# Setup, expert changes and the end of the expert stage of a four-layer kernel rearranged

### What does this kernel compute?

```python
def layer0(x, expert, Wi, bi, Wo, bo, gamma, beta):     # Wi[expert]: 256x1024, Wo[expert]: 1024x256
    h = gelu(x @ Wi[expert] + bi[expert])
    r = h @ Wo[expert] + bo[expert] + x
    return layernorm(r, 1e-12) * gamma[expert] + beta[expert]

def layer1(src, mask, timestep, bias, W_ada, b_ada, ...):
    emb = silu(sin_emb(timestep)) @ W_ada + b_ada        # one row of 512 for each sample
    scale, shift = split(emb, 2)
    x = layernorm(src) * (1 + scale) + shift
    q, k, v = heads(x @ Wq + bq), heads(x @ Wk + bk), heads(x @ Wv + bv)   # 16 heads of 16
    p = softmax(where(mask, -inf, q @ k.T / 4 + bias))
    x = x + (p @ v) @ Wo + bo
    return x + gelu2(layernorm(x) * g2 + beta2 @ W1 + b1) @ W2 + b2

def layer2(x, safety, U, V, ...):
    basis = gram_schmidt(U) @ gram_schmidt(V).T
    strength = sigmoid(gate(mean(x))) * sigmoid(safety)
    return x + strength * ((x @ basis @ basis.T[:, :32]) @ resp_w.T + resp_b + safety_bias)

def layer3(x, condition, ...):                           # condition 0, 1 or 2 picks the small MLP
    return layernorm(x + mlp[condition](x)) * gamma + beta
```

### What does the change do?

- The routing for experts and classes is done in one pass over tiles of double width; the source rows are kept as bytes and read as one word for each tile. The constants and the first expert's weights are loaded by ScalarE's queue.
- TensorE runs four matmuls of 128x512 on constants, which nothing reads, before it turns the first tile.
- The mask is loaded in 32 pieces, one with each piece of the attention weights, instead of as a whole in the setup. In the tile loop of SyncE the store now stands ahead of the piece.
- The embedding (its sine and SiLU, matmul, bias, store to DRAM) moves from the setup to behind the last expert tile, and the boundary fills of the class layer go behind the table loads.
- At a change of expert, ScalarE casts the next weights right behind the last tile of the loop before, the first two ahead of reading the bounds. In each tile VectorE's selection of a row (`gs_select`) moves from the tile's start to behind the second split.
- Behind the last expert tile, gain and offset run on VectorE, and so does the modulation of attention tile 0; four small operations on biases go from GpSimd's setup to that place.

```diff
@@ sync (SyncE)
-            sp.dma_start(cst[:, :], const).then_inc(s["const_in"], 16)
...
-            def a_next(g):
-                src = slots(sp, src_i, 0, g * QS + QS, B - 1)
+            def a_next(g):
+                src = sources(sp, g + 1)
...
-            for b2 in range(2):
-                sp.dma_start(mask8[b2 * S:(b2 + 1) * S, :, :],
-                             inp["mask_Bx1xSxS_bk0"].rearrange("(n b) o q k -> b q (n o) k", b=2)[b2])\
-                    .then_inc(s["mask_in"], 16)
-
-            sp.wait_ge(s["emb_done"], 1)
-            sp.dma_start(emb_dram, emb).then_inc(s["emb_out"], 16)
...
             def piece_in(g):
...
+                sp.wait_ge(s["mask_in"], g * 32)
+                for b2 in range(2):
+                    sp.dma_start(mask8[b2 * S:(b2 + 1) * S, bass.ds(n * PAIRS, PAIRS), :],
+                                 inp["mask_Bx1xSxS_bk0"][bass.ds(n * QS, QS)].rearrange("(a b) o q k -> b q (a o) k", b=2)[b2])\
+                        .then_inc(s["mask_in"], 16)
...
                 with sp.Fori(g0, g1) as g:
+                    a_store(g)
                     piece_in(g + 1)
-                    a_store(g)
                     a_next(g + 1)
 
             sp.wait_ge(s["route_ready"], 3)
+            fill_c()
+            sp.wait_ge(s["wrap_ready"], 1)
             piece_in(0)
             a_next(0)
...
             n_a = total(sp, 0)
+            sp.wait_ge(s["emb_done"], 1)
+            sp.dma_start(emb_dram, emb).then_inc(s["emb_out"], 16)
             a_store(n_a)
@@ tensor (TensorE)
-            route(1)
-            pe.wait_ge(s["route_ready"], 2)
+            pe.wait_ge(s["turned"], 4)
+            for c in range(4):
+                pe.matmul(bank(7), ident, cst[:, 0:512], start=True, stop=True)
             a_turn(0)
-
-
-            pe.wait_ge(s["setup_act"], 3)
-            for c in range(KC):
-                last = pe.matmul(bank(6), wrap[:, c, :], w_ada[:, c, :], start=(c == 0), stop=(c == KC - 1))
-            last.then_inc(s["setup_ps"], 1)
+            pe.wait_ge(s["route_ready"], 3)
...
+            pe.wait_ge(s["setup_act"], 3)
+            pe.wait_ge(s["ada_w_in"], 32)
+            for c in range(KC):
+                last = pe.matmul(bank(4), wrap[:, c, :], w_ada[:, c, :], start=(c == 0), stop=(c == KC - 1))
+            last.then_inc(s["setup_ps"], 1)
             pe.wait_ge(s["gs_done"], 1)
@@ scalar (ScalarE)
+            act.dma_start(cst[:, :], const).then_inc(s["const_in"], 16)
+            act.wait_ge(s["time_in"], 16)
+            act.dma_start(stage[:, 0, :].rearrange("p (k n) -> p k n", k=KC),
+                          inp["L0_cond_Wi"][0].rearrange("(k p) n -> p k n", p=P)).then_inc(s["a_w_in"], 16)
+            act.dma_start(stage[:, 1, :].rearrange("p (k n) -> p k n", k=FC),
+                          inp["L0_cond_Wo"][0].rearrange("(k p) n -> p k n", p=P)).then_inc(s["a_wo_in"], 16)
+
+            def cast_weight(e, n, first):
+                act.wait_ge(s["a_w_in" if n < 2 else "a_wo_in"], e * 16 + 16)
+                if n == 2 and first is not None:
+                    act.wait_ge(s["a_fc2"], first)
+                hi, _, staged = w_piece(n)
+                act.activation(hi, staged, ACT.Copy).then_inc(s["a_w_hi" if n < 2 else "a_w_mid"], 1)
...
-            with act.Fori(0, E) as e:
+            def a_tiles(e):
                 g0, g1 = bounds(act, 0, e)
-                act.wait_ge(s["a_w_in"], e * 32 + 32)
-                for n in range(4):
-                    if n == 2:
-                        act.wait_ge(s["a_fc2"], g0)
-                    hi, _, staged = w_piece(n)
-                    act.activation(hi, staged, ACT.Copy).then_inc(s["a_w_hi" if n < 2 else "a_w_mid"], 1)
                 with act.Fori(g0, g1) as g:
...
+            with act.Fori(0, E - 1) as e:
+                a_tiles(e)
+                cast_weight(e + 1, 0, None)
+                cast_weight(e + 1, 1, None)
+                act.wait_ge(s["const_in"], 16)
+                g0, _ = bounds(act, 0, e + 1)
+                cast_weight(e + 1, 2, g0)
+                cast_weight(e + 1, 3, g0)
+            a_tiles(E - 1)
+            act.wait_ge(s["wrap_ready"], 1)
+            act.activation(wrap, wrap, ACT.Sin).then_inc(s["setup_act"], 1)
+            act.wait_ge(s["setup_act"], 2)
+            act.activation(wrap, wrap, ACT.Silu).then_inc(s["setup_act"], 1)
             n_a = total(act, 0)
             normalise_out("a", n_a, n_a * 16)
 
 
-            act.wait_ge(s["b_w_lo"], n_a)
-            act.wait_ge(s["b_w_in"], n_a * 16 + 16)
-            act.wait_ge(s["emb_out"], 16)
-            load_ada(act, 0)
             first = slots(act, slot_i, 0, 2, A_SLOTS - 1, 2)
...
             load_quad(act, [n + QS for n in first], l0_out, s["b_x_in"], 2)
+            act.wait_ge(s["emb_out"], 16)
+            load_ada(act, 0)
             act.wait_ge(s["a_w_lo"], 2 * E)
             load_bias(act, 0)
@@ vector (VectorE)
             def a_tile(g):
-                dve.wait_ge(s["gs_step"], g + 1)
-                gs_select(g)
                 finish("a", g, xb[:, :, :], 1e-12)
...
                     if j == 1:
+                        dve.wait_ge(s["gs_step"], g + 1)
+                        gs_select(g)
                         dve.wait_ge(s["gs_high"], g + 1)
                         low(uvt_l[:, :], uvt, uvt_h[:, :]).then_inc(s["gs_low"], 1)
...
             finish("a", n_a, xb[:, :, :], 1e-12)
-            dve.wait_ge(s["emb_out"], 16)
...
+            dve.wait_ge(s["setup_ps"], 4)
+            then(dve.tensor_tensor(emb, bank(4), b_ada, ALU.add))
+            dve.tensor_scalar(emb[:, 0:D], emb[:, 0:D], 1.0, None, ALU.add).then_inc(s["emb_done"], 1)
+            dve.wait_ge(s["a_norm"], n_a + 1)
+            dve.tensor_tensor(yout[:, :, :], yout[:, :, :], erows[:, 1, E - 1:E, :].to_broadcast([P, PAIRS, D]), ALU.mult)\
+                .then_inc(s["a_gain"], 1)
+            dve.wait_ge(s["a_gain"], n_a + 1)
+            dve.tensor_tensor(yout[:, :, :], yout[:, :, :], erows[:, 2, E - 1:E, :].to_broadcast([P, PAIRS, D]), ALU.add)\
+                .then_inc(s["a_y"], 1)
...
                 normalise(xm, xin, mv1, rstd1).then_inc(s["b_norm"], 1)
+                if isinstance(i, int) and i == 0:
+                    dve.wait_ge(s["b_norm"], 1)
+                    dve.wait_ge(s["b_ada_in"], 16 * QS)
+                    dve.tensor_tensor(xm[:, :, :], xm[:, :, :], ada[:, :, 0:D], ALU.mult).then_inc(s["b_scaled"], 1)
+                    dve.wait_ge(s["b_scaled"], 1)
+                    dve.tensor_tensor(xm[:, :, :], xm[:, :, :], ada[:, :, D:2 * D], ALU.add).then_inc(s["b_xm"], 1)
+                    dve.wait_ge(s["m_hi_ready"], 1)
+                    dve.tensor_tensor(m_lo[:, :, :], ps[:, 3, :].rearrange("p (c n) -> p c n", c=KC),
+                                      m_hi[:, :, :].bitcast(F32), ALU.subtract).then_inc(s["m_ready"], 1)
```

More of the change, by code:

```diff
@@ L300, in build @@
         junk = xm[0:2 * R, 1, :]
-        qv = ht[0:R, 0, :]
-        c_t = ht[0:R, 1, :]
+        qv = stage[0:R, 1, 0:D]
+        c_t = stage[0:R, 1, D:2 * D]
         basis_t = xm
@@ L374, in slots, with sources @@
                     for j in range(count)]
+        def sources(eng, g):
+            src_word = src_bytes[:, :].bitcast(I32)
+            word = eng.value_load(src_word[0:1, bass.ds(g, 1)])
+            return [nc.s_assert_within(eng.compute_val((word >> (8 * q)) & 255), 0, B - 1,
+                                       skip_runtime_bounds_check_because="each byte is a sample's number")
+                    for q in range(QS)]
         def load_quad(eng, src, of, sem_in, at=0):
@@ L593, in _ @@
             pe.wait_ge(s["const_in"], 16)
-            pe.wait_ge(s["idx_in"], 48)
-            pe.transpose(ps[:, 7, 0:COLS_W], cols_in[:, :], ident[0:COLS_W, 0:COLS_W]).then_inc(s["setup_ps"], 1)
[L599 to L613, removed]
+            pe.wait_ge(s["routed"], 1)
+            hot = onehot[:, :, :].rearrange("p w e -> p (w e)")
+            pe.matmul(ps[:, 0, 0:2 * E], k("before"), hot, start=True, stop=True)
+            pe.matmul(ps[:, 1, 0:2 * E], k("ones"), hot, start=True, stop=True).then_inc(s["routed_ps"], 1)
+            for which in range(2):
+                pe.wait_ge(s["routed"], 2 + which)
+                pe.matmul(ps[0:1, (2, 1)[which], 0:A_SLOTS], k("sample"), placed[:, which, :], start=True, stop=True)\
+                    .then_inc(s["routed_ps"], 1)
+            for which in range(2):
+                last = pe.matmul(ps[0:1, 6, which * B:(which + 1) * B], slot_of[:, which:which + 1], ident,
+                                 start=True, stop=True)
+            last.then_inc(s["routed_ps"], 1)
+            pe.wait_ge(s["cols_here"], 16)
+            pe.transpose(ps[:, 7, 0:COLS_W], cols_in[:, :], ident[0:COLS_W, 0:COLS_W]).then_inc(s["setup_ps"], 1)
+            pe.wait_ge(s["small_in"], 16 * 8)
             for c in range(KC):
@@ L987, in _ @@
```

(58 more changed lines are left out.)

192 lines of the change are left out of this document (79 added, 113 removed).

### What did one profiled run look like?

The page is one execution under the profiler, slowest core; times in us unless marked ns, Lnnn a source line. Parts: engine busy times, 40 slices in busy tenths (PEclk is TensorE's granted clock), DMA queues, the critical chain, the costliest instruction groups (busy, mean ns, idle before and its releaser), DMA issues.

```text
span 1698.2 us, 48158 instructions
## 1 busy us (share of the span) xinstructions
PE 1547.3 (91%) x15349; PEld 1476.8 (87%) x15350; DVE 1232.4 (73%) x2689; ACT 981.5 (58%) x1891; POOL 911.2 (54%) x824
## 2 busy tenths in 40 slices
PE   4899999999984899999999999999999999688996
PEld 3889989988883899999999999999999998588895
DVE  5577777777764677777777777878787876378765
ACT  3356555555552466666666666666666665355664
POOL 5455565556555465656565656565656562055433
PEclk9899999999995899999999999999999999799997
DMA  8321221222115243434343434343434340134322
GB/s 239 118 97 44 97 95 46 93 93 93 44 53 105 61 79 70 85 69 85 68 85 68 86 68 87 67 87 67 87 66 88 66 82 11 31 99 115 90 64 65
DMA packets 239607, 136.43 MB, mean 80 GB/s; under 512 B 156223, under 2 KB 228185, under 8 KB 239065
## 3 DMA queue, kind: packets, MB, share of 16 engines
q1 hardware_dynamic: 225689, 125.44, 32.1%
q10 hardware_dynamic: 13888, 10.62, 2.4%
HBM read 107.16 MB, written 28.84 MB: 80 GB/s over the span
## 4 chain that ended last, share of the span: by engine, by line
PE 70%; DVE 10%; issue 8%; ACT 3%; POOL 3%; ACTq 2%; SPq 2%; DMA 1%; DVEq 1%; POOLq 0%
PE ps L356 20%; PE ps L357 17%; PE ps L358 17%; PE ps L766 5%; PE ps L627 4%; DVE ht_h L1567 3%; PE ps L740 2%; PE ps L754 2%; DVE ht_l L1340 1%; DVE stats L1353 1%; ACT ps L1180 1%; PE ps L820 1%; POOL rstd L1933 1%; DVE hid_l L1340 1%; ACTq L1191 1%
## 5 line engine op out<-in xcount | busy, mean ns | idle before, releaser
L1340 DVE TENSOR_TENSOR hid_l<-hid,hid_h 128x512 fp32r<-128x512 f32 x264 | 187.2, 712 | 119.7 <-ACT hid_h L1109 80.8
L356 PE MATMUL ps<-xh,wc_hi 128*128 128x256 f32 x720 | 208.3, 289 | 26.9 <-DVE xl L1340 15.6
L356 PE MATMUL ps<-wc_hi,hid_h 128*128 128x256 f32 (+1 forms) x680 | 203.3, 299 | 18.6 <-DVE hid_l L1340 18.6
L358 PE MATMUL ps<-xh,wc_lo 128*128 128x256 f32 x720 | 204.9, 285 | 0.0
L357 PE MATMUL ps<-xl,wc_hi 128*128 128x256 f32 x720 | 204.9, 285 | 0.0
L1737 POOL TENSOR_TENSOR rstd<-vare,minus_half 128x2 f32<-128x2 f32 x99 | 77.8, 786 | 231.9 <-DVE vare L1362 231.9
L357 PE MATMUL ps<-wc_lo,hid_h 128*128 128x256 f32 (+1 forms) x680 | 195.7, 288 | 0.0
L358 PE MATMUL ps<-wc_hi,hid_l 128*128 128x256 f32 (+1 forms) x680 | 195.6, 288 | 0.0
L1021 ACT ACTIVATE hid<-ps,cols 128x256 f32<-128x256 f32 x272 | 114.1, 471 | 136.8 <-PE ps L358 136.8
L1883 POOL TENSOR_TENSOR stage<-stage,amax 128x1024 f32<-128x1024 f32 x64 | 122.1, 1908 | 115.9 <-DVE amax L1529 115.9
L356 PEld LDWEIGHTS ps<-xh,wc_hi 128*128 128x128 f32 x720 | 139.2, 193 | 34.5 <-DVE xl L1340 20.4
(11 more groups left out here) (276 smaller groups left out, 5119.3 us busy)
## 6 DMA issues: line engine op xcount, KB each, us to landing
stage<-fside_Bx16xSxS SPq DMA_DIRECT2D x124, 256.0 KB, 5.0
ada<-emb_dram SPq DMA_DIRECT2D x124, 128.0 KB, 2.8
xin<-x SPq DMA_DIRECT2D x144, 64.0 KB, 2.1
l_out<-yout SPq DMA_DIRECT2D x35, 256.0 KB, 2.3
out<-stage SPq DMA_DIRECT2D x140, 64.0 KB, 2.0
shared<-l_out ACTq DMA_DIRECT2D x34, 256.0 KB, 2.8
stage<-L_cond_Wi SPq DMA_DIRECT2D x8, 1024.0 KB, 5.0
stage<-L_cond_Wo SPq DMA_DIRECT2D x8, 1024.0 KB, 7.5
```

The lines of the kernel that those rows point to most:

```text
L356: pe.matmul(o, lhs[0], rhs[0], start=first, stop=False)
L358: return pe.matmul(o, lhs[1], rhs[0], start=False, stop=last)
L1340: return dve.tensor_tensor(out_t, whole, high.bitcast(F32), ALU.subtract)
```

### What were the times without the change?

| what | value |
|---|---|
| median of 3 executions | 1697.36 us (1697.08 to 1699.44) |
| profiled execution | 1700.01 us |
| its span | 1698.2 us |
| granted TensorE clock, mean | 0.965 |
| TensorE busy | 1547.3 us (91%) |
| VectorE busy | 1232.4 us (73%) |
| ScalarE busy | 981.5 us (58%) |
| GpSimd busy | 911.2 us (54%) |
| TensorE on the chain that ended last | 70% |

### What happened to the run time?

The edit saved 0.76% of the run time.

The changed kernel takes 1685.17 us as the median of four executions (1683.77 to 1688.06), against 1698.4 us for the kernel before in the same comparison: a ratio of 0.9924, 95% interval 0.9908 to 0.994. That is 13 us off, where 31 had been forecast. The profiled execution took 1688.06 us, the slowest of the four, with a span of 1686.2 us and a mean granted clock of 0.963. So the two traces lie 12.0 us apart.

What follows compares the result with a forecast made beforehand. TensorE was taken to bound the kernel after the setup; setup 15, expert changes 14 and end of stage 2 us sum to 31 us off, hence 1667 us, 8 times in 10 between 1655 and 1682.

Steps and rivals of the forecast that it cites:

- The setup: Before and in the first expert tile: earlier first matmul plus fewer first-tile waits, about 15 us off.
- an earlier first matmul: In the setup: first expert matmul at about 24 us instead of 31.52, 7.5 us off.
- the waits of the first tile that would go: First expert tile: 8 of 9.25 us of waits for hidden split and next input go, mask in pieces freeing the queue.
- The changes of expert: At seven changes of expert: 2 of 3.5 us of TensorE's waits go per change, 14 us off.
- a selection of 1.16 us out of the way: At each change of expert: selection moved behind the first splits takes about 1 us off the second wait.
- The first step: At changes of expert: casts started before the bounds are read close most of the 10.7 us wait for low-half weights.
- The end of the stage: Between expert and attention stages: GpSimd passes, gain and offset go to VectorE, late embedding takes most back; 2 us off.
- The strongest way to the other side: Serial late embedding before attention, mask pieces delaying 34 tiles' inputs over 1 us: costs 35 us, 1702 us; slower given 0.03.

### Why was the prediction right about the direction and wrong about the size?

**The main cause of the gain** of 13 us is that the second tile's input is issued 11.0 us earlier, at 36.78 us instead of 47.81, because the whole mask (13.47 us of issue) and the embedding's store are gone from SyncE's queue ahead of it. In the seven kernels in which TensorE waited for that input, the changed one's variants included, its cast on ScalarE came 5.3 us after the issue (5.9 in the one without warm-up, where the load was slower to issue). With the mask loaded as a whole again the input came 4.65 us later and the kernel took 1694.1 us, 9 us more than the changed one. The other 6.4 us of the earlier issue are read from the traces alone, and no kernel ran with them put back: 3.6 us for the embedding's store and the wait for it, 1.5 us for reading four source rows as one word (the prediction names no gain from it), and 1.8 us for a mask issue that began and ended sooner, less 0.5 us of small differences. By the trace, 10.2 of the 12.0 us are there at the third tile; the 2.6 us of the shorter class stage lie within what the same code took from kernel to kernel (214.6 to 217.9 us).

**The setup was put at 15 us and gave 10.2.** The prediction summed two terms, an earlier first matmul (7.5 us) and the waits of the first tile that would go (8 of 9.25 us). The first was right as a fact, 8.3 us, and wrong as a term: the earlier first matmul and the wait for the second input are one path, and a product that starts sooner waits longer for the same input. With the embedding's sine and SiLU back in front the first matmul started at 30.88 us instead of 23.18, and the kernel took 1684.7 us against 1685.2. Of the second term, the wait for the split stayed (2.99 us after 3.00) and 2.52 of 6.25 us stayed of the wait for the input. Even the 3.7 us that went were largely half clock taking the place of waiting: in four kernels that differ from the changed one elsewhere, TensorE waited 5.1 to 6.3 us for it. The queue was freed by less than the mask's 13.47 us, since the boundary fills behind took 9.37 us to issue instead of 5.20 and the first mask pieces took 1.94. The warm-up on TensorE was no part of the gain: without it the kernel took 1684.3 us.

**The changes of expert were put at 14 us and gave nothing.** This is the step that failed most. The prediction read TensorE's two waits at a change, 24.3 us in seven, as the end of chains on ScalarE and VectorE that could be shortened: casts ahead of the bounds and a selection of 1.16 us out of the way. The chain that ended them ran over GpSimd. While GpSimd subtracts the late half of the expert's second weight (two pieces, 4.75 us), VectorE's cast of the first hidden values stands, 2.62 us instead of 0.43, and whatever VectorE saves before that it spends in a longer cast. With that subtraction left out (seven experts then multiply by a wrong low half, so it is no kernel to use) the time was 1659.0 us, each change tile fell from 17.59 to 13.64 us, and the cast never took over 0.43 us. TensorE did not wait for the split itself, whose pieces were there in time. With the selection back in its old place the kernel took 1686.4 us; with ScalarE's casts back behind the bounds 1683.3 us, and the waits summed to 22.1 us as against 22.0. In the total, both parts of the change that act here are worth nothing that can be told, where 2 us per change had been forecast. The first step, that earlier casts close the first wait, was half right: it fell from 10.7 to 5.2 us.

**The clock took back what little was gained there.** The second product of a change tile starts 0.57 us earlier than before (11.98 us behind the input's cast instead of 12.55), yet the mean period went from 17.29 to 17.59 us. TensorE's clock fell to half behind the wait for the hidden split at three of seven changes before (18.1 us, against 16.7 at the four others) and at all seven after (17.6). In three kernels with the same waits as the changed one, 4 of 21 change tiles kept the full clock and took 16.4 to 16.5 us. So such a fall costs 1.2 us there (1.4 in the kernel before), and without it the change would have been worth 0.3 us per change. The early casts alone are worth 0.4 us where the clock stays full (16.43 us against 16.85 with them undone). With the early casts undone the waits were 1.86 and 1.71 us instead of 0.74 and 2.39, the cost came at one change of seven, and the mean period was 17.04 us. The prediction counted waits only, and the clock at changes not at all.

**The end of the stage was put at 2 us and gave 1.4**, the difference of the first attention matmul (11.3 us earlier) to the last input cast (9.9 us earlier). VectorE's passes took 0.69 us as assumed. The late embedding does stand on this stretch, with a wait of TensorE for its SiLU of 1.28 us and a product of 1.98 us; what it cost the passage was not tried. The 1.4 us are not in the total: the second attention tile lost 1.9 us to a lower granted clock (0.76 instead of 0.79), and by the first load of the class stage the lead was 9.4 us.

**The strongest way to the other side** was a late embedding in series and mask pieces that delay each tile's input, for 35 us. The sum of it did not come: the passage with the embedding in it became shorter, and the pieces delay nothing that shows. A pair of mask pieces holds the queue for 1.56 us in the tile at 87.70 us, and ordinary tiles have a period of 12.50 us, no longer than before (12.58).

### What carries over to other kernels?

Two waits of one tile that follow each other must not be summed until it is known whether they hang on one path; the arrival that ends last (here a load, by its place in the queue) sets the gain, and what starts earlier ahead of it only waits longer. Before an operation is taken off an engine's chain, look whether a later instruction of that chain is longer than its own median: if it ends as GpSimd's does, the chain is GpSimd's, and what is saved before it is lost. (Here it was the cast of 2.62 us with a median of 0.43.) And what a fall of TensorE's clock costs depends on what comes behind it: a product that anyway waits for its successor's operand can run at half clock for nothing, the same behind the last wait costs 1.2 to 1.4 us here.

### What was not expected of the hardware?

- A cast of 128x512 on VectorE takes 0.43 us alone and up to 2.63 us when GpSimd's two-input subtraction of 128x1024 (2.39 us) started before it. With ScalarE's casts back, an operation on 128x2 numbers (0.15 us elsewhere) was the first to meet it and took 2.39 us. An addition of the residual with one operand in PSUM (0.67 us, in the kernel before at 99.81 us) beside the same GpSimd instruction was not lengthened. It works the other way too: GpSimd's cast of 128x192 took 1.34 us while VectorE subtracted weights, 0.34 us elsewhere.
- The clock fell differently at places of the same work: in the kernel before it stayed full behind waits of 1.7 and 2.0 us at two changes and fell at a third with the same waits, and behind 1.3 and 2.4 us it stayed full once and fell twice. Behind 0.74 and 2.39 us it fell at all seven changes of the changed kernel and stayed full at 4 of 21 in three of its variants. What decides it was not tried.
- The same issues did not hold SyncE's queue for the same time: seven fills of 256 KB took 5.20 us in one place and 9.37 us when they stood 16 us earlier, where the DMA engines were busier (share 0.90 over 15 to 30 us, 0.77 over 30 to 45 us before). Behind the whole mask, in the experiment, they took 5.28 us. Two mask loads in runs of 64 bytes held it for 13.47 us, and their removal brought the next input 4.65 us forward, not 13.
- Without the warm-up TensorE's first product ran at half clock and cost nothing that can be told: the wait behind it was 1.03 us and not 2.99.
